# The target's score as a 129th column of the one-hot expansion in a graph network's placing stage

## What was changed

The target's score leaves `score` and is taken from `expand`: the two score columns of `H` swap places, so that the target's is column 128, right behind the features, and each expansion multiplies 129 columns. Eight expansions of 129 columns take three PSUM banks (3, 3 and 2 tiles) in place of two (4 and 4), so ScalarE copies three times a group. With six banks for the expansions of two groups, places and low-digit scores have one bank each in place of two. The target's score arrives in SBUF in column 128 of `rows`, and VectorE's `bias` adds it there, after waiting for the copies.

```diff
-    WIDE = NT + 1
+    AT = D + 1
+    BANKS = ((0, 3), (3, 6), (6, 8))
...
-        picked = wide[:, 0:U * WIDE].rearrange("p (j q n) -> p j q n", j=PER, q=G8)
-        placed = wide[:, U * WIDE:U * (WIDE + NT)].rearrange("p (j q n) -> p j q n", j=PER, q=G8)
+        picked = wide[:, 0:U * NT].rearrange("p (j q n) -> p j q n", j=PER, q=G8)
+        placed = wide[:, U * NT:2 * U * NT].rearrange("p (j q n) -> p j q n", j=PER, q=G8)
+        places, lo_scores = (k.psum[:, b, 0:G8 * NT] for b in (1, 0))
+        expansion = lambda j, b: k.psum[:, 2 + len(BANKS) * j + b, :]
...
                 def score(i, j):
                     n = PER * i + j
-                    pe.wait_ge(rel_used, n + 1 + PER)
                     pe.wait_ge(lo_ready, n + 1 + PER)
                     pe.wait_ge(read, n + 1)
                     for q in range(G8):
-                        cols = k.psum[:, j, q * WIDE:(q + 1) * WIDE]
-                        pe.matmul(cols[:, 0:NT], is_lo[:, j, q * P:(q + 1) * P], src_score[:], start=True, stop=True)
-                        mm = pe.matmul(cols[:, NT:WIDE], is_rel[:, j, q * P:(q + 1) * P],
-                                       H[:, bass.ds(regs["node"][G8 * j + q], 1), D + 1:D + 2], start=True, stop=True)
+                        mm = pe.matmul(lo_scores[:, q * NT:(q + 1) * NT], is_lo[:, j, q * P:(q + 1) * P], src_score[:],
+                                       start=True, stop=True)
                     mm.then_inc(scored, 1)
...
-                    for h in range(2):
-                        pe.wait_ge(rows_ready, 2 * n + h + 1)
-                        for q in range(G * h, G * h + G):
-                            mm = pe.matmul(k.psum[:, 4 + 2 * j + h, (q % G) * D:(q % G + 1) * D],
-                                           is_rel[:, j, q * P:(q + 1) * P], H[:, bass.ds(regs["node"][G8 * j + q], 1), 0:D],
+                    pe.wait_ge(rel_used, n + 1 + PER)
+                    for b, (first, past) in enumerate(BANKS):
+                        pe.wait_ge(rows_ready, len(BANKS) * n + b + 1)
+                        for q in range(first, past):
+                            mm = pe.matmul(expansion(j, b)[:, (q - first) * AT:(q - first + 1) * AT],
+                                           is_rel[:, j, q * P:(q + 1) * P], H[:, bass.ds(regs["node"][G8 * j + q], 1), 0:AT],
                                            start=True, stop=True)
                         mm.then_inc(expanded, 1)
...
-                    for h in range(2):
-                        a.wait_ge(expanded, 2 * n + h + 1)
-                        nc.scalar.copy(rows[:, G8 * j + G * h:G8 * j + G * h + G, 0:D],
-                                       k.psum[:, 4 + 2 * j + h, :].rearrange("p (q d) -> p q d", d=D)).then_inc(rows_ready, 1)
+                    for b, (first, past) in enumerate(BANKS):
+                        a.wait_ge(expanded, len(BANKS) * n + b + 1)
+                        nc.scalar.copy(rows[:, G8 * j + first:G8 * j + past, 0:AT],
+                                       expansion(j, b)[:, 0:(past - first) * AT].rearrange("p (q d) -> p q d", d=AT)
+                                       ).then_inc(rows_ready, 1)
...
                 def bias(i, j):
+                    at = slice(G8 * j, G8 * j + G8)
                     v.wait_ge(chain, 4 * (PER * i + j) + 2)
-                    v.tensor_scalar(part[:, 2, G8 * j:G8 * j + G8], part[:, 1, G8 * j:G8 * j + G8], k.soft[:, 0:1], None,
-                                    ALU.add).then_inc(chain, 1)
+                    v.wait_ge(rows_ready, len(BANKS) * (PER * i + j + 1 + PER))
+                    v.scalar_tensor_tensor(out=part[:, 2, at], in0=part[:, 1, at], scalar=k.soft[:, 0:1], in1=rows[:, at, D],
+                                           op0=ALU.add, op1=ALU.add).then_inc(chain, 1)
...
-                        if u % G == 0:
-                            g.wait_ge(rows_ready, 2 * n + u % G8 // G + 1 + 2 * PER)
                             g.sem_inc(pool_turn, 1)
```

More of the change, by code:

```diff
@@ L331, in _ @@
                         link(v.scalar_tensor_tensor(out=junk[:, 0:D], in0=wide_row[:, 0:D], scalar=1.0, in1=a_w, op0=ALU.mult,
-                                                    op1=ALU.mult, accum_out=wide_row[:, D + side:D + side + 1]))
+                                                    op1=ALU.mult, accum_out=wide_row[:, D + 1 - side:D + 2 - side]))
                 link(v.memset(k.none[:], 0.0))
@@ L894, in phase_place @@
         used = 2 * U * P
-        mask = room16[:, used:used + U * WIDE].rearrange("p (j q n) -> p j q n", j=PER, q=G8)
-        used += U * WIDE
+        mask = room16[:, used:used + U * NT].rearrange("p (j q n) -> p j q n", j=PER, q=G8)
+        used += U * NT
         digits = room16[:, used:used + U * NT].rearrange("p (j n) -> p j n", j=PER)
@@ L972, in place @@
                     pe.wait_ge(digit_in[j], 16 * i + 16)
-                    pe.matmul(k.psum[:, 2 + j, 0:G8 * NT], k.earlier[:], mask[:, j, :, 0:NT], start=True, stop=False)
-                    pe.matmul(k.psum[:, 2 + j, 0:G8 * NT], k.worth[0:3, :], digits[0:3, j, :],
-                              start=False, stop=True).then_inc(placed_done, 1)
+                    pe.matmul(places, k.earlier[:], mask[:, j].rearrange("p q n -> p (q n)"), start=True, stop=False)
+                    pe.matmul(places, k.worth[0:3, :], digits[0:3, j, :], start=False, stop=True).then_inc(placed_done, 1)
                 def score(i, j):
                     n = PER * i + j
-                    pe.wait_ge(rel_used, n + 1 + PER)
                     pe.wait_ge(lo_ready, n + 1 + PER)
@@ L1003, in _ @@
                 a.sem_inc(lo_ready, PER)
-                a.sem_inc(rows_ready, 2 * PER)
+                a.sem_inc(rows_ready, len(BANKS) * PER)
                 order.fill_rest(a, tiled)
@@ L1043, in _ @@
                 v.sem_inc(scored, PER)
-                v.sem_inc(read, PER)
-                v.sem_inc(place_read, PER)
+                v.sem_inc(read, 1)
+                v.sem_inc(place_read, 1)
                 link = vector_chain(node_chain, v)
@@ L1090, in _ @@
                 norm.vector(link, v, Y, k.X[:], scale_and_add, linear, (0, 2, 4, 6))
-                v.memset(mask[:, :, :, NT:WIDE], 1.0)
                 keep(v.tensor_scalar(slot_of, k.lane_i[:], U - 1, None, ALU.bitwise_and))
@@ L1102, in _ @@
                 linear.wait_sums(v, linear.count - 1)
-                v.tensor_copy(src_score[:], H[:, :, D]).then_inc(src_known, 1)
+                v.tensor_copy(src_score[:], H[:, :, D + 1]).then_inc(src_known, 1)
                 v.wait_ge(bias_in, 16)
@@ L1107, in matrices @@
                     v.wait_ge(rel_in[j], 16 * i + 16)
-                    v.wait_ge(rows_ready, 2 * (PER * i + j) + 2)
+                    v.wait_ge(rows_ready, len(BANKS) * (PER * i + j + 1))
                     v.tensor_scalar(is_rel[:, j, :], rel[:, j, :], k.part[:, 0:1], None, ALU.is_equal).then_inc(rel_used, 1)
@@ L1113, in make_mask @@
                     v.wait_ge(placed_done, n + 1)
-                    v.tensor_tensor(mask[:, j, :, 0:NT], k.lane[:, 0:NT].unsqueeze(1).to_broadcast([P, G8, NT]),
+                    v.tensor_tensor(mask[:, j], k.lane[:, 0:NT].unsqueeze(1).to_broadcast([P, G8, NT]),
                                     k.hi_cols[:, eight(i, j)].unsqueeze(2).to_broadcast([P, G8, NT]),
@@ L1120, in pick_place @@
                     v.wait_ge(placed_done, n + 1 + PER)
-                    v.tensor_tensor(placed[:, j], k.psum[:, 2 + j, 0:G8 * NT].rearrange("p (q n) -> p q n", q=G8),
-                                    mask[:, j, :, 0:NT], ALU.mult).then_inc(place_read, 1)
+                    v.tensor_tensor(placed[:, j].rearrange("p q n -> p (q n)"), places, mask[:, j].rearrange("p q n -> p (q n)"),
+                                    ALU.mult).then_inc(place_read, 1)
                 def pick_score(i, j):
@@ L1126, in pick_score @@
                     v.wait_ge(scored, n + 1 + PER)
-                    v.tensor_tensor(picked[:, j].rearrange("p q n -> p (q n)"), k.psum[:, j, 0:G8 * WIDE],
+                    v.tensor_tensor(picked[:, j].rearrange("p q n -> p (q n)"), lo_scores,
                                     mask[:, j].rearrange("p q n -> p (q n)"), ALU.mult).then_inc(read, 1)
                 def sum_place(i, j):
-                    v.wait_ge(place_read, PER * i + j + 1 + PER)
+                    v.wait_ge(place_read, PER * i + j + 2)
                     v.tensor_reduce(part[:, 0, G8 * j:G8 * j + G8], placed[:, j], AX.X, ALU.add).then_inc(chain, 1)
                 def sum_score(i, j):
-                    v.wait_ge(read, PER * i + j + 1 + PER)
+                    v.wait_ge(read, PER * i + j + 2)
                     v.tensor_reduce(part[:, 1, G8 * j:G8 * j + G8], picked[:, j], AX.X, ALU.add).then_inc(chain, 1)
                 def bias(i, j):
+                    at = slice(G8 * j, G8 * j + G8)
                     v.wait_ge(chain, 4 * (PER * i + j) + 2)
```

(5 more changed lines are left out.)

## What the kernel has to compute

```python
h = x @ W_w + W_b
row, col = (edge_index[0], edge_index[1])        # row = src, col = dst (edges are sorted by dst)
a_src, a_dst = (a_w[:DIM], a_w[DIM:])
e = h[row] @ a_src + h[col] @ a_dst + a_b
e = jax.nn.leaky_relu(e, negative_slope=0.01)
attention = jax.nn.softmax(e, axis=0)
msg = attention * h[col]
out = jax.ops.segment_sum(msg, row, num_segments=N_NODES)
```

## The kernel as it stood

| | |
|---|---|
| median of 3 runs | 6204.46 us (6202.08 to 6227.46) |
| profiled execution, its own time | 6210.42 us |
| its span | 6208.6 us |
| PE busy | 4158.0 us (67%) |
| PEld (weight loads) busy | 3627.0 us (58%) |
| DVE busy | 2972.0 us (48%) |
| ACT busy | 1646.1 us (27%) |
| POOL busy | 3393.9 us (55%) |
| mean granted TensorE clock | 0.737 of full speed |

### Its profile

How to read it: one execution, slowest core, us unless ns; L and a number is a source line. 1 busy time by engine, 2 the same in 40 slices (tenths; PEclk the granted TensorE clock), 3 DMA queues, 4 the chain that set the end, 5 groups by cost and what they waited for, 6 DMA issues and landing times. The chain is left out here.

```text
span 6208.6 us, 76241 instructions
## 1 busy us (share of the span) xinstructions
PE 4158.0 (67%) x19917; PEld 3627.0 (58%) x19917; DVE 2972.0 (48%) x8048; ACT 1646.1 (27%) x2985; POOL 3393.9 (55%) x3536
## 2 busy tenths in 40 slices
PE   3555555557788878779744444444568888888887
PEld 3545455446777777768644444444456666767765
DVE  5444444464333333327845555555564444444445
ACT  0101111113222222228722222222233333333331
POOL 3666666533666666667445555555525555555550
PEclk7666666666555555659977766767689999999999
DMA  4333333344222222228533333333334444444541
GB/s 102 88 83 87 85 87 89 84 74 108 79 84 81 84 86 88 84 68 227 162 117 97 99 98 99 99 97 100 99 110 136 129 132 132 132 131 133 136 127 49
DMA packets 491437, 649.05 MB, mean 105 GB/s; under 512 B 94519, under 2 KB 354059, under 8 KB 490798
## 3 DMA queue, kind: packets, MB, share of 16 engines
q0 software_dynamic: 132032, 325.99, 18.9%
q1 hardware_dynamic: 346462, 312.02, 18.0%
q10 hardware_dynamic: 12560, 6.52, 0.7%
HBM read 554.38 MB, written 89.82 MB: 104 GB/s over the span
## 5 line engine op out<-in xcount | busy, mean ns | idle before, releaser
L1596 POOL DMA_INDIRECT R<-table_ps,r_idx x832 | 788.6, 948 | 741.9 <-DVE r_idx L1670 395.2
L1376 POOL DMA_INDIRECT R<-table_kv,h_idx x832 | 798.4, 960 | 662.4 <-DVE h_idx L1449 348.8
L1181 POOL DMA_INDIRECT by_src<-R,p_idx x832 | 828.0, 995 | 589.3 <-issue 256.1
L646 POOL DMA_INDIRECT R<-table,c_idx x784 | 746.5, 952 | 492.1 <-issue 309.0
L1406 PE MATMUL psum<-R,h_oh 128*128 128x137 f32 x1664 | 346.5, 369 | 741.0 <-issue 419.5
L679 PE MATMUL psum<-R,c_oh 128*128 x1664 | 369.5, 391 | 579.4 <-DVE R L738 458.7
L1406 PEld LDWEIGHTS psum<-R,h_oh 128*128 128x128 f32 x1664 | 297.2, 258 | 784.8 <-issue 783.1
L1731 DVE TENSOR_TENSOR R<-R,psum 128x256 f32 x832 | 345.4, 415 | 744.3 <-remote 482.9
L679 PEld LDWEIGHTS psum<-R,c_oh 128*128 128x128 f32 x1664 | 315.1, 283 | 630.6 <-issue 630.6
L1618 PE MATMUL psum<-w_L_gnn_re_w,r_ea 128*128 128x256 f32 x1664 | 550.1, 411 | 165.0 <-DVE X L1710 126.1
L1619 PE MATMUL psum<-R 128*128 x1664 | 535.4, 402 | 26.8 <-issue 26.5
(11 more groups left out here) (337 smaller groups left out, 7731.9 us busy)
## 6 DMA issues: line engine op xcount, KB each, us to landing
R<-by_src SPq DMA_DIRECT2D x220, 260.0 KB, 3.2
r_ea<-in_ea_t SPq DMA_DIRECT2D x832, 64.0 KB
R<-in_ea_t SPq DMA_DIRECT2D x196, 256.0 KB
R<-rel_rows SPq DMA_DIRECT2D x104, 256.0 KB
R<-lo_rows SPq DMA_DIRECT2D x104, 256.0 KB
h_rel<-rel_rows SPq DMA_DIRECT2D x208, 128.0 KB
r_rel<-rel_rows SPq DMA_DIRECT2D x208, 128.0 KB
by_src<-R,p_idx POOLq DMA_INDIRECT x832
```

Of the source, the lines that this page charges most:

```text
L646: g.indirect_dma_start(out=rows[:, u, :], out_offset=None, in_=table, in_offset=bass.IndirectOffsetOnAxis(ap=idx[:, j // GROUPS % 2, u:u + ...
L1181: g.indirect_dma_start(out=by_src, out_offset=bass.IndirectOffsetOnAxis(ap=idx[:, u:u + 1], axis=0), in_=rows[:, u, :], in_offset=None).th ...
L1376: g.indirect_dma_start(out=rows[:, u, :], out_offset=None, in_=table, in_offset=bass.IndirectOffsetOnAxis(ap=idx[:, u:u + 1], axis=0)).the ...
L1596: g.indirect_dma_start(out=rows[:, u, :], out_offset=None, in_=table, in_offset=bass.IndirectOffsetOnAxis(ap=idx[:, u:u + 1], axis=0)).the ...
```

## Expected

After the change GpSimd's scatters were to bound the placing stage: 1057 us plus 45 us for TensorE's gaps, about 1105 us, 215 us less; 6204 - 215 = 5990 us, range 5950 to 6080.

## Measured

Run time went down by 0.82%.

The changed kernel took 6145.31 us (median of 10 runs, 6124.93 to 6158.03) against 6197.69 us for the kernel before (10 runs): a ratio of 0.9918, with a 95% interval of 0.9895 to 0.9941. That is 52 us less, where the forecast was 215 us less.

What follows compares the result with a forecast made beforehand.

Steps and rivals of the forecast that it cites:

- TensorE sets the pace before: Placing stage before the change: TensorE, busy 1090 of 1319 us, was taken to set the pace, 12.7 us per eight-tile group.
- The one-column matmuls are worth 180 to 350 us of TensorE, 330 likeliest: Score matmuls: removing 832 f32 matmuls of one column takes 180 to 350 us off TensorE, estimated 330, leaving near 990.
- GpSimd becomes the limit at 1.27 us a scatter, 1057 us: Placing stage after the change: GpSimd issues a scatter every 1.27 us, needs 1057 us for 832, and becomes the limit.
- The gaps get 45 us: Placing stage: two groups of buffering will not hide all of TensorE's long "issue" gaps, so 45 us are added.
- Single banks, third copy and the bias behind the copies cost nothing to speak of: Placing stage: banks are read while TensorE expands, ScalarE has room, and a group's 10.2 us of scatters cover the bias.

## Looking back

### Why the prediction was wrong

The main cause: in the placing stage TensorE is held up once GpSimd has issued scatters back to back for some 10 us, and gets on again when GpSimd has run dry. With the scatters cut loose from every semaphore, TensorE ran 462 of its 3505 matmul records in the 1133 us in which GpSimd issued, and the other 3043 in the 410 us after. In the real kernels the two therefore take turns: the scatters' own time, 832 x 1.277 = 1062 us, stays whatever is taken off TensorE, and only GpSimd's pauses can shrink. They were 239 us in all before the change and 187 after it, and the 52 us between them are the size of the measured gain (6197.69 to 6145.31 us). With the matmuls left out and nothing else changed the pauses were 189 us, and 184 and 189 in two further kernels without these matmuls, so the fall goes with the removal. Each of these sums is from one trace; that the first two differ by exactly the gain of the medians is luck.

- **TensorE sets the pace before (1090 us busy of 1319, idle time charged to "issue").** Wrong as to what lay behind it. Engines did stand behind TensorE, but TensorE stood behind GpSimd. Without scatters the kernel before ran its groups in 942 us, with no idle time on TensorE; with them they took 1319. 942 us is less than the scatters' own 1062, so TensorE's work alone did not set the pace; many of the "issue" gaps and slow matmuls were the mark of the hold-up.
- **The one-column matmuls are worth 180 to 350 us of TensorE, 330 likeliest.** The direction was right and the size too small: TensorE's busy time in the stage fell by 409 us (1079.8 to 670.8), and without scatters the change took the groups from 942 to 440 us, 503 us less. The granted clock rose with it (mean share 0.63 before, 0.99 after, in stretches with no idle time). Hardly any of this shows in the time of the real kernel, where TensorE mostly waits out the scatters.
- **GpSimd becomes the limit at 1.27 us a scatter, 1057 us.** The rate was right (1.277 us measured). It was not the limit in full: the stretch of scatters took 1272 us. Nor is it shown that 1057 us can be reached: with every tie cut, 832 scatters took 1138 us.
- **The gaps get 45 us.** This is the step that failed, the term that carried the sum. The stretch of scatters was 210 us longer than GpSimd's own steps (1272 - 1062): 187 us in 36 pauses of about 5 us each, and 23 us in small delays. That is over four times the allowance. I took TensorE's gaps for something that two groups of buffers would mostly hide, as if TensorE ran on while GpSimd issues. It does so only for a short time. Of the signals that tell VectorE that a group's scores are done, 72 were on time and 70 of these came within 12 us of GpSimd's restart after a pause; 31 were late, 30 of them came after those 12 us, and the latest was 25 us behind the recorded end of its matmuls. So GpSimd runs out of finished groups again and again. What the removal could move was how much TensorE gets done in such a turn. Before, 49 of 52 runs of scatters had 16 of them, two groups; after, 29 of 37 had 24, three groups, which is 36 pauses in place of 51, each about 5 us as before. By the mean pause a group in a turn of three takes 11.9 us, in a turn of two 12.5. That this is the whole account is not shown: in the change without its wait for the copies 21 runs had 24 and 20 had 16, 41 pauses, and their sum was 189 us all the same.
- **Single banks, third copy and the bias behind the copies cost nothing to speak of.** Not refuted: no run shows a cost clear of the noise, and none shows that it is nil. The removal alone in the kernel before took 6137 us (ratio 0.9903, 0.987 to 0.9935), with single banks added 6134 us, and the change without its wait for the copies 6129 us (0.9883, 0.9858 to 0.9908), all with intervals that overlap that of the change (0.9918, 0.9895 to 0.9941). TensorE's new wait of 207 us for VectorE's read of the one score bank therefore cost nothing that shows: with the bank single and nothing else of the change, a wait of this kind of 124 us left the time as it was.

What stays open is by what path the issuing of scatters holds TensorE. It is neither the bytes (8 in place of 520 a row: 1277 against 1272 us) nor the rows (16 in place of 128, cut loose: 428 matmul records in 1133 us against 462). Nor was it shown why the hold-up sets in only some 10 us after GpSimd's restart, or what sets the length and the number of the pauses.

### What to carry to other kernels

An engine whose consumers wait for it and whose own idle time is charged to "issue" is not shown to be short of time: compare the end of its work on record with the moment the waiting engine starts. Where that is many microseconds, look for what else runs then, and leave that out once before counting on savings. And where two engines take turns, count how many groups are finished in a turn, before and after. Here 503 us of TensorE's time became 52 us of the kernel's, with mostly three groups in a turn in place of two.

### What the runs showed of the hardware

- With indirect DMAs issued back to back by GpSimd for 1133 us, TensorE came nearly to a stop: one matmul record in 2.5 us (1133 / 462) in place of 0.15 us (11 in 1.67 us), with no semaphore between them; with 16 rows in place of 128 it was 428 records in 1133 us.
- The hold-up sets in late: in the changed kernel 70 of the 72 signals of TensorE that reached VectorE on time came within 12 us of GpSimd's restart after a pause, all of them while it was issuing, and 30 of the 31 late ones (over 3 us behind the recorded end of the matmuls) came later than that.
- A matmul's end on record can lie long before its semaphore arrives: up to 25 us in the changed kernel, and VectorE waited 42.9 us at most for one where the scatters ran loose.
- With 832 one-column f32 matmuls among 50- and 128-column ones, TensorE showed no idle time in 942 us and was granted a mean clock of 0.63; without them 0.99 in 440 us. (The two kernels also differ in banks and copies.)
